# Keys times minus beta on Pool at a step's end, and an output product in two halves

### What is the reference?

```python
def step(S, inp):
    qt, kt, vt, gt, bt = inp
    S = S * jnp.exp(gt)[..., :, None]
    u = (vt - jnp.einsum('bhk,bhkv->bhv', kt, S)) * bt[..., None]
    S = S + kt[..., None] * u[..., None, :]
    ot = jnp.einsum('bhk,bhkv->bhv', qt, S)
    return (S, ot)
...
g = -jnp.exp(A_log) * jax.nn.softplus(g + dt_bias.reshape(1, 1, H, D))
beta = jax.nn.sigmoid(hidden_states @ Wb)
q = l2norm(q.reshape(B, T, H, D)) * D ** (-0.5)
k = l2norm(k.reshape(B, T, H, D))
...
o = kda_scan(q, k, v, g, beta)
go = (hidden_states @ Wga @ Wgb).reshape(B, T, H, D)
o = rmsnorm(o, o_norm_w) * jax.nn.sigmoid(go)
o = o.reshape(B, T, H * D) @ Wo
```

### What was edited?

Pool's product `ab` of decay and minus beta, made at level 2 of the step before, is dropped. Instead Pool multiplies the normed keys by minus beta (`kb`) at the step's end, and DVE multiplies `kb` by the decay. The output product goes to `blank[2]`. In the middle steps its first half is issued at level 6, ahead of that level's `back_w`, and its second half where the whole stood, in front of U. The sum into x on DVE moves ahead of the key norm, and the waits follow.

```diff
             def front_late(s):
-                pool.wait_ge(a_done, s + 1)
+                pool.wait_ge(qk_done, s + 1)
                 pool.wait_ge(s_nb, 16 * (s + 1))
-                nc.gpsimd.tensor_tensor(ab, D[0], neg_beta, ALU.mult).then_inc(ab_done, 1)
+                nc.gpsimd.tensor_tensor(kb, KS, neg_beta, ALU.mult).then_inc(kb_done, 1)
...
             (Pool, diagonals)
-                if s < STEPS - 1:
-                    pool.wait_ge(ab_done, s + 2)
...
             (Pool, the loop of steps)
                     back_level(s - 1, l)
-                    if l == 2 and s < STEPS:
-                        front_late(s)
...
                 if s < STEPS:
                     back_reset(s - 1)
+                    front_late(s)
                 finish_weights(s - 1)
...
             (DVE, front_decayed)
-                dve.wait_ge(ab_done, s + 1)
+                dve.wait_ge(kb_done, s + 1)
+                dve.wait_ge(a_done, s + 1)
...
-                nc.vector.tensor_tensor(KQ[:, 0, :], KS, ab, ALU.mult).then_inc(kq0_done, 1)
+                nc.vector.tensor_tensor(KQ[:, 0, :], kb, D[0], ALU.mult).then_inc(kq0_done, 1)
...
             (DVE, the loop of steps; finish_sum reads blank[2] in place of blank[1])
                 back_inverse(s - 1, LEVELS - 1)
+                if s > 1:
+                    finish_sum(s - 2)
                 if s < STEPS:
                     front_norms(s)
                 back_right_side(s - 1)
-                if s > 1:
-                    finish_sum(s - 2)
...
             (PE, front_early, level 0)
-                    if s > 2:
-                        pe.wait_ge(xadd_done, s - 2)
...
             (PE, finish_out)
                 if part == 0:
-                    pe.wait_ge(ln_read, min(s + 3, STEPS))
+                    pe.wait_ge(th_done, min(s + 3, STEPS))
...
-                    last = mm(blank[1][:, T * m:T * m + T], wo_s[:, g, P * m:P * m + P], of_head(oT, g),
+                    last = mm(blank[2][:, T * m:T * m + T], wo_s[:, g, P * m:P * m + P], of_head(oT, g),
...
             (PE, back_end)
                 if finish:
-                    for part in range(4):
-                        finish_out(s - 1, part)
+                    finish_out(s - 1, 2)
+                    finish_out(s - 1, 3)
...
                 if front:
+                    if finish:
+                        pe.wait_ge(xadd_done, s)
                     pe.wait_ge(th_done, s + 2)
                     front_rows(s + 1, 0)
...
             (PE, the loop of steps, between back_tx and back_w)
+                    if l == LEVELS - 1 and not first and not last_step:
+                        finish_out(s - 2, 0)
+                        finish_out(s - 2, 1)
```

More of the change, by code:

```diff
@@ L145, in macaron_program @@
         sp = take(GW)
-        ab = take(GW)
+        kb = take(GW)
         th = take(GW)
@@ L249, in macaron_program @@
             sem("silu_done"), sem("qk_sq"), sem("sumsq_done"), sem("norm_ln"), sem("rnorm_done"))
-        th_done, sp_step, sp_done, a_done, ab_done, gate_done = (
-            sem("th_done"), sem("sp_step"), sem("sp_done"), sem("a_done"), sem("ab_done"), sem("gate_done"))
+        th_done, sp_step, sp_done, a_done, kb_done, gate_done = (
+            sem("th_done"), sem("sp_step"), sem("sp_done"), sem("a_done"), sem("kb_done"), sem("gate_done"))
         vt_done, bv_done, qk_done, kq0_done, diag_done, diag_ev = (
@@ L331, in front_beta @@
                 if s > 0:
-                    sp_eng.wait_ge(ab_done, s)
+                    sp_eng.wait_ge(kb_done, s)
                 sp_eng.dma_start(neg_beta, d["beta"][G * s:G * s + G].rearrange("g t -> (g t)").partition_broadcast(P)
@@ L1166, in finish_sum @@
                 dve.wait_ge(wo_done, s + 1)
-                nc.vector.tensor_tensor(x[:, :, :], x[:, :, :], blank[1].rearrange("p (m t) -> p m t", m=KT), ALU.add
+                nc.vector.tensor_tensor(x[:, :, :], x[:, :, :], blank[2].rearrange("p (m t) -> p m t", m=KT), ALU.add
                                         ).then_inc(xadd_done, 1)
```

### What does the profiler show before the change?

The page is one execution under the profiler, slowest core; times in us unless marked ns, Lnnn a source line. Parts: engine busy times, 40 slices in busy tenths (PEclk is TensorE's granted clock), DMA queues, the critical chain, the costliest instruction groups (busy, mean ns, idle before and its releaser), DMA issues.

```text
span 420.7 us, 13491 instructions; the slowest of 8 cores (410.8 to 420.7 us)
## 1 busy us (share of the span) xinstructions
PE 346.9 (82%) x6056; PEld 287.0 (68%) x6056; DVE 220.1 (52%) x446; ACT 190.9 (45%) x368; POOL 115.1 (27%) x147
## 2 busy tenths in 40 slices
PE   4979879849987998889998889855987877897777
PEld 4869768647765776567676577544765766786677
DVE  0662534789973779931879832757223224112511
ACT  2702445978746196362195371300135475413521
POOL 0114012044464235361344451426620000000100
PEclk9979889969999999887999888965599989999959
DMA  8993003970002600001200001800000000000000
GB/s 218 261 312 124 3 1 60 378 265 3 5 5 73 231 4 3 3 3 23 81 2 5 3 2 30 323 4 5 3 2 0 2 0 0 2 0 0 2 0 14
DMA packets 6425, 25.78 MB, mean 61 GB/s; under 512 B 2384, under 2 KB 2912, under 8 KB 4960
## 3 DMA queue, kind: packets, MB, share of 16 engines
q1 hardware_dynamic: 6368, 24.92, 18.4%
HBM read 24.77 MB, written 0.15 MB: 59 GB/s over the span
## 4 chain that ended last, share of the span: by engine, by line
PE 51%; DVE 20%; ACT 18%; DMA 4%; issue 4%; SPq 2%; POOL 1%; DVEq 0%; ACTq 0%
DVE arena L1023 8%; PE psB L1304 7%; PE psA L1737 5%; DMA arena<-ent_wT_dram 4%; PE psA L1525 4%; DVE arena L1115 4%; PE psB L1724 2%; PE psA L1327 2%; PE psA L1450 2%; PE psB L1557 2%; ACT L539 2%; PE psB L1653 2%; PE psB L1311 2%; PE psA L1443 2%; PE psB L1590 2%
## 5 line engine op out<-in xcount | busy, mean ns | idle before, releaser
L468 POOL TENSOR_TENSOR arena<-arena 128x512 f32<-128x512 f32 (+1 forms) x28 | 31.3, 1117 | 99.1 <-PE psB L1549 82.2
L1023 DVE SCALAR_TENSOR_TENSOR arena<-psA,par,arena 128x255 f32<-128x255 f32 (+2 forms) x120 | 47.9, 470 | 0.0
L1115 DVE TENSOR_TENSOR arena<-arena 128x1024 f32<-128x1024 f32 (+1 forms) x28 | 41.3, 1477 | 0.1
L1436 PE MATMUL psA<-hT,slots 128*128 128x256 f32 x160 | 39.5, 391 | 1.0 <-DVE arena L1066 0.7
L1436 PEld LDWEIGHTS psA<-hT,slots 128*128 128x128 f32 x160 | 28.9, 189 | 5.3 <-DVE arena L1066 0.8
L728 ACT ACTIVATE arena<-psB 128x128 f32<-128x128 f32 (+2 forms) x24 | 8.3, 347 | 40.9 <-PE psB L1574 31.5
L882 DVE SCALAR_TENSOR_TENSOR hT<-psB,bias,rstd 128x128 f32<-128x128 f32 x32 | 9.6, 346 | 28.1 <-ACT rstd L562 28.1
L1549 PEld LDWEIGHTS psB<-arena 128*32 128x32 f32 x1280 | 14.6, 119 | 12.8 <-issue 5.7
L1574 PEld LDWEIGHTS psB<-arena 32*32 32x32 f32 x1024 | 12.1, 119 | 16.0 <-DVE arena L1091 8.6
L1549 PE MATMUL psB<-arena 128*32 128x32 f32 x1280 | 17.3, 208 | 6.9 <-DVE arena L1057 3.8
L1304 PE MATMUL psB<-hT,w 128*128 128x128 f32 x128 | 19.5, 312 | 4.2 <-DVE hT L882 2.4
(11 more groups left out here) (234 smaller groups left out, 774.0 us busy)
## 6 DMA issues: line engine op xcount, KB each, us to landing
slots<-head_w_dram SPq DMA_DIRECT2D x4, 2048.0 KB, 13.1
arena<-ent_pw_dram SPq DMA_DIRECT2D x2, 1024.0 KB, 13.1
arena<-ent_wT_dram SPq DMA_DIRECT2D x2, 1024.0 KB, 15.2
arena<-beta_rows SPq DMA_DIRECT2D x4, 512.0 KB, 6.7
wo_slot<-wo_dram SPq DMA_DIRECT2D x4, 512.0 KB, 6.0
slots<-w_gu_dram SPq DMA_DIRECT2D x1, 2048.0 KB, 11.2
w_at<-w_at_dram SPq DMA_DIRECT2D x1, 1280.0 KB, 15.6
arena<-path_w_dram SPq DMA_DIRECT2D x2, 512.0 KB, 17.0
```

The costliest lines, as they stand in the source:

```text
L468: nc.gpsimd.tensor_tensor(ks, ks, dsel.broadcast_to(list(ks.shape)), ALU.mult).then_inc(ks_done, 1)
L1023: ins = nc.vector.scalar_tensor_tensor(y[:, shift:], src[:, 0:T - shift], w, y[:, shift:], ALU.mult, ALU.add)
L1115: nc.vector.tensor_tensor(kp, kp, dm, ALU.mult).then_inc(upd_done, 1)
L1436: last = mm(of_head(dst, g), slot[:, off + DH * k:off + DH * k + DH], hT[:, k, :], start=(k == 0), stop=(k == KT - 1))
```

### How long did it take before?

| what | value |
|---|---|
| median of 3 runs | 426.45 us (425.92 to 429.97) |
| the profiled execution, its own time | 422.44 us |
| span of its slowest core (core 0) | 420.7 us |
| spans of the other cores | 410.8 to 420.5 us |
| PE, DVE, ACT, POOL busy, share of the span | 82%, 52%, 45%, 27% |
| chain that ended last: PE, DVE, ACT, POOL | 51%, 20%, 18%, 1% |

### Faster or slower?

The kernel now needs 2.6% less time.

The changed kernel takes 414.56 us (median of 4 runs, 413.87 to 415.12) against 426.19 us for the kernel before (4 runs): a ratio of 0.974, 95% interval 0.970 to 0.978, so about 11 us less (9.3 to 12.7). In the profiled executions the times are 414.96 against 422.44 us and the spans of the slowest core 413.1 (core 7) against 420.7 us (core 0).

The account below looks back on a forecast made before the run. DVE was taken as the limit at level 2, PE at the end of the second and third step. 2 x 1.0 + 2 x 0.9 = 3.8 us less gave about 422.6 us, between 419.5 and 426.0.

Parts of the forecast that it names:

- about 0.9 us, twice: End of second and third step: half the output product fills PE's idle time, half skips the logarithm wait; 0.7 to 1.0 us.
- The wait for the logarithm: In front of U: the output product waits 0.68 us for ScalarE's logarithm to free its bank; the change removes this.
- The work stays on PE: Output product, 5.92 us, at the step end: its work stays on PE; only 0.7 to 1.0 us of idle time goes.
- 1.0 us less in the two steps: Level 2: without Pool's product beside it, DVE's update of keys and queries, 2.21 us, gets 1.0 us shorter in two steps.
- Pool's multiply ahead of R: Step end: Pool's multiply follows the key norm, keys at about 196.3, done at about 198.7 us, still ahead of R.
- the earlier sum into x: Step end: the 0.68 us sum leaves DVE's tail, but DVE idles 0.46 us there already, so it gives nothing.
- The way to the slower side: Pool's multiply and weight scaling late or colliding: 2 us lost in three steps, about 430 us; slower by over 1%: 0.06.

### Why was the prediction wrong?

The main cause of the measured outcome is the output product's part of the change, through PE: its wait for the logarithm is gone, and PE's granted clock, which before fell to half at the end of steps 2 and 3 on every core (a fall, in what follows), now mostly stays up. The stretch meant is the one from DVE's copy out of PSUM at level 6 to DVE's addition of R to the values: it took 16.4 us before and takes 13.3 after, 3.1 us less in each of these two of the four steps. With the output product changed and Pool's multiply left where it was, the two steps won 3.0 and 3.6 us of the 4.4 and 3.7 that the whole change wins; with Pool's multiply moved alone they won 0.8 and 0.1.

- **The step end, "about 0.9 us, twice": the term that was mis-sized; it measured 3.1 us, twice.** The prediction counted PE's idle time in the trace of the kernel before and took the durations of the products as given. Two things were hidden there.
  - The wait for the logarithm was read as 0.68 us. Put back alone into the changed kernel, it cost 1.5 us per step where the clock stayed up (14.44 against 12.93 us from level 6 to R), with 1.36 us of it to be seen as idle time. Before, the rest of the wait was covered by PE work at half clock: on core 0 the transposes ahead of it took 1.11 us and the product ahead of them 1.37, at full clock 0.66 and 1.14. At two of the 16 step ends before, the clock was still up at that wait, and there the wait was 1.37 us in the kernel before itself.
  - "The work stays on PE": it stayed, but at another price. The 5.92 us of the output product were 3.6 us of work at full clock (3.62 where the whole product ran without a fall). The profile before had it: the granted clock read 0.50 through most of that product. The falls cost, by estimate, 2.0 us per step before (16.4 us against the 14.4 of the changed kernel with the wait put back, where no fall came) and 0.4 us after, since 4 of 16 step ends still fall: 1.6 us of the 3.1.
- **That the clock follows what PE does in these gaps is shown, not argued.** With the wait for the logarithm alone put back into the changed kernel, falls came at 10 of 14 step ends instead of 4 of 16; with that wait filled by products that nobody reads, at 0 of 16. The kernel before, with nothing moved and its gaps filled in the same way, had no fall at any of 14 step ends (16 of 16 unfilled), and its output product took 3.62 us; its step 3 took 60.0 us instead of 61.5, its step 2 62.0 as before, where level 0 came later ahead of any filler. The fillers also added 2.3 to 3.7 us of PE work, more than the gaps held, so how much is due to idle time and how much to the small products between the gaps is not separated.
- **Level 2, "1.0 us less in the two steps": right at its place.** The update of keys and queries takes 1.18 us instead of 2.21 and level 3 comes 1.0 us earlier in both steps. Further down it changes: at level 6 the lead is 1.3 us in step 2 and 0.6 in step 3, where Pool's gate product now overlaps the next update (1.68 us on core 7). Part of the lead is again the clock, which about 30 us into a step fell in 15 of 16 steps before and 8 of 16 after. So that the two leads, 1.9 us, come near the 2.0 us forecast is partly luck.
- **Pool's multiply ahead of R: right, with little to spare.** On core 7 it ends at 194.09 us in step 2, and DVE's addition of R starts at 194.53. DVE's key product behind it takes 1.88 us beside Pool's weight scaling, but the time from R to the next step is 5.3 us as before, so neither that nor the earlier sum into x shows in the time. The way to the slower side did not come about.
- **The range** (419.5 to 426.0 us) rested on idle time alone and so left out what the clock could give back; 414.56 us lies 5 us below it. The two middle steps account for 8.1 us in the profiles; the rest of the 11 us between the timed runs is not located by them.

The Trainium skill, page "TensorE: Matmul & The Clock Gate", section "A second HAM failure mode: psum-queue depth-cycling", describes a kernel in which PE "micro-idles between MM groups frequently enough" that its clock goes back and forth between half and full. The trace of the kernel before agrees: at 14 of 16 step ends PE's gaps between level 6 and the fall were about 0.3 and 0.7 us (0.31 and 0.68 on core 0), none longer. The Trainium skill, page "SBUF — State Buffer", section "Who interferes with whom", says that a DVE instruction with two inputs in SBUF contends with a GpSimd instruction that reads SBUF, and that one waits until the other is done. The trace agrees here too: in the kernel before, Pool's product at level 2 ended at 160.02 us, and DVE's update of 2.21 us, begun inside it, ended at 161.11, 1.09 us later; alone it takes 1.18.

### What carries over to other kernels?

Before costing a change at a place where PE is the limit, read the granted clock of that stretch beside the durations: at 0.50 a product can take nearly twice its time at full clock (half of the output product 3.54 us instead of 1.89), and what is done about gaps of 0.3 to 1.4 us ahead of it can be worth more than the gaps. A wait that is short in the trace may be short only because the engine that waits was slow on its way to it (0.68 us here, 1.37 at full clock). Whether a gap costs clock can be tested directly, by filling it with products that nobody reads.

### What was not expected of the hardware?

In the kernel before, PE's clock fell at 16 of 16 step ends, and at 14 of them nothing but gaps of about 0.3 and 0.7 us, with small products between them, stood between level 6 and the fall; with the gaps filled it fell at none of 14. Where some gaps were left it fell at some ends and not at others in the same kernel (4 of 16, 5 of 14, 8 of 14, 10 of 14), while the stretches without a fall agreed within 0.03 us on all cores of a kernel.
